# Two fused transformer layers on one core: another order of the second layer's work, and finer pieces of two steps of the first

## The chip, the core and the metric

The kernel runs on one core of a Trainium2 chip. The metric is the device time of one execution in microseconds (us). The kernel before takes 3481.59 us (median of three runs, 3481.34 to 3483.84).

## What is computed

Two layers, each of the form x = x + attention(norm(x)) + experts(norm(x)), on x of 4 batches x 1024 tokens x 128 channels, in float32. The second layer, cut to what matters here:

```python
xn = _layernorm(x, axis=-1)
x = x + _L1_attn_ref(xn, ...) + _L1_ffn_ref(xn, ...)

# attention: random features instead of a softmax over tokens, 16 heads of 8, 64 features
q_prime = _favorp(q, proj, is_query=True)      # exp(proj q - |q|^2/2 - max over features)
k_prime = _favorp(k, proj, is_query=False)     # the same with one maximum per head
out = (q_prime @ (k_prime^T v)) / clip(q_prime @ sum(k_prime), 0.01)

# experts: top 2 of 8, and one expert that every token passes
top_w, top_i = jax.lax.top_k(xf @ gate_w + gate_b, 2)
gw = softmax(top_w)
out = sum over e of combine[:, e] * (gelu(xf @ w1[e] + b1[e]) @ w2[e] + b2[e])
shared = gelu(xf @ ws1 + bs1) @ ws2 + bs2
```

The first layer has a softmax attention, and beside it an attention whose value and output projections are each a mixture of 8 experts for each of 8 heads; their gates are sigmoids of which the two largest are kept and divided by their sum.

## The kernel before, in words

One program, whose work is put by hand on five engines' instruction streams: SyncE (SP, plain DMAs), TensorE (PE, matmuls), VectorE (DVE), ScalarE (ACT) and GpSimd (POOL, which also issues the indirect DMAs). Each stream is in program order; semaphores tie them together. Float32 operands of the projections are split into an upper and a lower part, and `matmul3` (L90 to L92) makes one product of three matmuls. `lower` (L79, L80) makes the lower part: source minus upper part.

**Layer 0** (`layer0`, up to some 2700 us) runs 32 steps, 4 batches x 8 heads. In each step PE makes the head's expert values (L90 to L92 into a PSUM tile of the ring `m_ring`), which DVE multiplies by the gates (`m_vprod`, L1154), scores, probabilities, their transposes (L306) and the outputs (`m_oprod`, L1216 on DVE). Pieces of another batch's work are put between by `batch_work(i, place)` (L1385ff): among them `gates(b, part)`, which picks the two best experts for the next batch in 2 halves of 16 parts, one part at a place, in the steps s = 1 to 5 of a batch. Part 13 is a chain of five small operations on DVE (L1312 to L1316), each of which waits for the one before; part 14 is two multiplications of 128x512 (L1319, L1320). On POOL, `lower_wv` and `lower_wo` (L784 to L794) make the lower parts of each step's expert weights, 128x1024 in one instruction.

**Layer 1** (`main1`) goes by batches b = 0 to 3 and, in each, 18 slots u = 0 to 17; every engine's stream is the same double loop. A slot holds a piece of the batch's attention (`key_peaks` at u = 2 to 5, `query_peaks` u = 6 to 9, `key_features` u = 9 to 12, `query_features` u = 13 to 16, `project` at u = 17 and at u = 0 of the next batch). PE's results go to a ring of three PSUM tiles. Three other kinds of work are laid into the slots by tables:

- **The shared expert**: 8 units of 512 tokens, each two halves of the hidden layer (`hidden`, L90 to L92 with `m_xh,m_w`, then a GELU on ACT) and an output (`output`, L1889). Each batch does two, at u = 2, 4, 6 and 11, 12, 14.
- **The groups of the routed experts**: NG = 39 groups of 256 rows that go to one expert each. `group_slots()` gives each slot its group slots; the k-th turns group k's rows (L1912), and makes the output of group k-2 (L1933) and the hidden layer of group k-1 (L1922). They begin at slot 27 (batch 1, u = 9): 9 in batch 1, 27 in batch 2 (two in each even slot), 5 in batch 3. POOL fetches each group's weights by an indirect DMA (`fetch_weights`, L2403). Before, in batch 0, POOL sends each token's row to its two places in a list in DRAM (`send_rows`, L2391, 64 indirect DMAs of 128 rows), and after, in batch 3, it fetches each token's two answers (`fetch_answers`, L2414, another 64); `add_answers` on DVE (L2084) adds them to x, at u = 10 to 13, 15, 16 of batch 3 and, for the last two of eight, behind the loop. `store_out` on SP (L1687) stores 512 tokens' x when their answers are added.
- **Sums into x**: attention's projection, the experts' biases and the shared expert's output are made in PSUM, copied from there to SBUF (by ACT into `extra`, by DVE into `mixed`), and added to x on POOL (`add_attn` L2430, `add_biases` L2422, `add_mixed` L2383).

ACT and POOL split the batch's normalised input into `m_xh` (`upper_x`, `lower_x`); the shared expert reads it.

## Time and profile before

| | |
|---|---|
| median of three runs | 3481.59 us |
| the profiled execution | 3486.07 us |
| its span (first to last instruction) | 3484.3 us |
| mean granted TensorE clock | 0.944 |
| instructions | 49858 |
| busy: PE | 3086.6 us (89%) |
| busy: PE's weight loads (PEld) | 2108.5 us (61%) |
| busy: DVE | 2385.8 us (68%) |
| busy: POOL | 1823.9 us (52%) |
| busy: ACT | 1552.7 us (45%) |

The profile is one execution of the program. Busy time is time in which an engine has an instruction in work; instructions that only wait or issue a plain DMA are not counted. "Idle before" is the time for which the engine sat idle before a group of instructions, with what released it ("issue": nothing that the profile shows). A granted clock of 1.00 is 2.4 GHz, 0.50 is 1.2 GHz. The span and the time differ by 1.8 us, and the profiled execution is 4.5 us longer than the median.

### The profile page before, as it was taken

The numbers are of one execution on the slowest core, as the hardware profiler recorded it, in microseconds if no ns is written. First come the engines' busy times: TensorE is split into PE (matmuls) and PEld (weight loads), VectorE is DVE, ScalarE is ACT, GpSimd is POOL, SyncE is SP. The second block draws the span as 40 slices with busy tenths as digits, with TensorE's granted clock in tenths as the row PEclk, the third lists the DMA queues.
The fourth block names the chain that finished last, engine by engine and source line by source line (L and its number), as shares of the span: only waits on it lengthen the run. The fifth ranks groups of instructions, "written<-read, shape, count | busy, mean of one in ns | idle before, by whom it ended". The sixth has DMA issues, their size and how long they took to land. (4 is left out here: it accounts for less than half of the span.)

```text
span 3484.3 us, 49858 instructions
## 1 busy us (share of the span) xinstructions
PE 3086.6 (89%) x17486; PEld 2108.5 (61%) x17486; DVE 2385.8 (68%) x3698; ACT 1552.7 (45%) x2731; POOL 1823.9 (52%) x2090
## 2 busy tenths in 40 slices
PE   2899999999999999999999999999999257888863
PEld 1566666666665666666666666666666244667642
DVE  6778888887788887888888887877786331332222
ACT  1354544455554445455444454555545013444421
POOL 1466655566665666656656655665665154121134
PEclk6999999999999999999999999999999667999986
DMA  4000001000100000010001100100000220133211
GB/s 147 19 20 24 25 18 35 29 20 21 33 25 21 29 29 20 21 33 26 23 17 32 32 27 20 33 26 20 23 23 8 48 67 28 33 106 103 78 35 43
DMA packets 143148, 123.37 MB, mean 35 GB/s; under 512 B 28459, under 2 KB 123957, under 8 KB 142901
## 3 DMA queue, kind: packets, MB, share of 16 engines
q1 hardware_dynamic: 130884, 88.88, 9.0%
q0 software_dynamic: 9712, 28.93, 2.7%
q10 hardware_dynamic: 2304, 2.36, 0.4%
q8 instruction: 143, 2.34, 0.3%
q14 instruction: 105, 0.85, 0.1%
HBM read 91.56 MB, written 28.57 MB: 34 GB/s over the span
## 5 line engine op out<-in xcount | busy, mean ns | idle before, releaser
L1141 DVE TENSOR_REDUCE m_peaks<-m_ring 128x1 f32<-128x512 f32 x1024 | 652.8, 684 | 126.3 <-PE m_ring L265 119.2
L910 ACT ACTIVATE m_expA<-m_ring 128x512 f32<-128x512 f32 x1024 | 546.6, 600 | 421.8 <-PE m_ring L340 297.2
L801 POOL TENSOR_TENSOR m_vprod<-m_vprod 128x512 f32<-128x512 f32 x256 | 333.4, 1302 | 624.3 <-DVE m_vprod L1154 623.0
L810 POOL TENSOR_TENSOR m_oprod<-m_oprod 128x512 f32<-128x512 f32 x256 | 327.6, 1280 | 331.3 <-DVE m_oprod L1216 331.0
L318 PE MATMUL m_ring<-m_probT,m_vs 128*128 128x256 f32 x2048 | 465.8, 381 | 1.7 <-ACT m_probT L891 1.7
L891 ACT ACTIVATE m_probT<-m_ring 128x512 f32<-128x512 f32 x512 | 283.7, 600 | 366.7 <-PE m_ring L306 337.2
L318 PEld LDWEIGHTS m_ring<-m_probT,m_vs 128*128 128x128 f32 x2048 | 390.5, 191 | 59.9 <-ACT m_probT L891 2.2
L1154 DVE TENSOR_TENSOR m_vprod<-m_ring,m_gate 128x512 f32<-128x512 f32 x512 | 341.4, 687 | 78.1 <-POOL m_vs L803 54.9
L1184 DVE TENSOR_REDUCE m_neg<-m_wide 128x1 f32<-128x1024 f32 x256 | 312.6, 1221 | 104.3 <-PE m_wide L92 104.0
L1216 DVE TENSOR_TENSOR m_oprod<-m_ring,m_go 128x512 f32<-128x512 f32 x512 | 346.9, 688 | 30.0 <-PE m_ring L92 15.7
L881 ACT ACTIVATE m_prob<-m_wide,m_neg 128x1024 f32<-128x1024 f32 x256 | 287.8, 1124 | 104.4 <-DVE m_neg L1184 104.4
L306 PE MATMUL m_ring<-k_ident,m_prob 128*128 128x128 f32 x2048 | 277.2, 277 | 26.8 <-DVE m_peaks L1141 26.0
L306 PEld LDWEIGHTS m_ring<-k_ident,m_prob 128*128 128x128 f32 x2048 | 234.0, 142 | 93.0 <-issue 66.4
L355 PE MATMUL m_sums<-m_expA,m_v 128*32 128x512 f32 x2048 | 273.6, 606 | 1.5 <-ACT m_expA L910 1.4
L90 PE MATMUL m_ring<-m_wvs,m_xs 128*128 128x512 f32 x512 | 237.7, 464 | 34.4 <-DVE m_oprod L1216 23.5
L265 PE MATMUL m_ring<-m_ks,m_qs 32*128 32x512 f32 x1024 | 229.0, 502 | 33.3 <-DVE m_qs L1133 28.5
L90 PE MATMUL m_wide<-m_xs,m_yT 128*128 128x512 f32 x512 | 231.5, 452 | 9.2 <-DVE m_qs L1173 5.7
L340 PE MATMUL m_ring<-m_qs,m_ks 32*128 32x512 f32 x1024 | 217.4, 488 | 3.1 <-DVE m_vprod L1154 2.6
L90 PE MATMUL m_ring<-m_wos,m_ctxT 128*128 128x512 f32 x512 | 216.3, 422 | 0.7 <-ACT m_expA L910 0.6
L811 POOL TENSOR_TENSOR m_oprod<-m_oprod 128x256 f32<-128x256 f32 x256 | 197.3, 771 | 20.1
L92 PE MATMUL m_ring<-m_wvs,m_xs 128*128 128x512 f32 x512 | 206.1, 402 | 0.0
L91 PE MATMUL m_ring<-m_wvs,m_xs 128*128 128x512 f32 x512 | 205.6, 402 | 0.0
(289 smaller groups left out, 5496.5 us busy)
## 6 DMA issues: line engine op xcount, KB each, us to landing
m_wraw<-in_v_w SPq DMA_DIRECT2D x32, 512.0 KB, 4.1
m_qf<-q_dram SPq DMA_DIRECT2D x128, 128.0 KB, 2.7
m_wraw<-in_o_w SPq DMA_DIRECT2D x32, 512.0 KB, 4.0
q_dram<-m_kf SPq DMA_DIRECT2D x24, 256.0 KB, 4.3
m_xg<-listed SPq DMA_DIRECT2D x39, 128.0 KB, 2.1
answers<-m_yg SPq DMA_DIRECT2D x39, 128.0 KB, 1.8
listed<-m_oprod SPq DMA_DIRECT2D x9, 512.0 KB, 6.6
sums_dram<-m_sumsT ACTq DMA_DIRECT2D x128, 18.0 KB
```

The source lines that it names most:

```text
L90: pe.matmul(out, wh, xh, start=True, stop=False)
L306: last = pe.transpose(ps[:, c * P:(c + 1) * P], prob[t % 2][:, (4 * h + c) * P:(4 * h + c + 1) * P], ident[:, :])
L318: last = pe.matmul(ps[:, 0:2 * P], vs[n % 2][:, k, :], probT[g % 2][:, k, :], start=(k == 0), stop=(k == TPB - 1))
L801: vchain(pool.tensor_tensor(vprod[:, 0:512], vprod[:, 0:512], vprod[:, 512:1024], ALU.add))
L810: ochain(pool.tensor_tensor(op[:, 0:512], op[:, 0:512], op[:, 512:1024], ALU.add))
L881: act.activation(prob[t % 2][:, :], wide.home["scores", n, t][:, :], ACT.Exp, bias=neg[t % 2][:, :], accum_out=den[n % 2][:, t:t + 1]).the ...
L891: act.activation(probT[g % 2][:, 4 * h:4 * h + 4, (t % 2) * P:(t % 2 + 1) * P], ring.home["probT", n, t, h][:, :].rearrange("p (c q) -> p ...
L910: act.activation(expA[hh][:, c * 512:(c + 1) * 512], ring.home["scT", n, k, hh, c][:, :], ACT.Exp)\
L1141: v.tensor_reduce(peaks[:, t, hh, c:c + 1], ring.home["peaks", n, t, hh, c][:, :], AX.X, ALU.max)\
L1154: v.tensor_tensor(vprod[:, c * 512:(c + 1) * 512].rearrange("p (e d) -> p e d", e=4), ring.home["values", n, t, c][:, :].rearrange("p (e d ...
L1184: v.tensor_reduce(neg[t % 2][:, :], wide.home["scores", n, t][:, :], AX.X, ALU.max, negate=True)\
L1216: v.tensor_tensor(oprod[t % 2][:, c * 512:(c + 1) * 512].rearrange("p (e d) -> p e d", e=4), ring.home["outputs", n, t, c][:, :].rearrange ...
```

## The change

In layer 0, `lower_wv` and `lower_wo` become four instructions of 128x256 each, and `gates` has 2 x 19 parts: the chain of part 13 is spread over 13 to 16, what was 14 and 15 becomes 17 and 18, and the second half runs on into step s = 6. In layer 1:

- the group slots are spread evenly over slots 19 to 53 (batch 1, u = 1, to batch 2, u = 17): 41 over 35 slots, two in six of them;
- the shared expert's units are done four in batch 0 and four in batch 3, at u = 2 to 13, none in batches 1 and 2;
- sums into x are made by DVE directly from PSUM; the copies on ACT and DVE and the sums on POOL go. `divide(b, 1)` on DVE moves from the next batch's u = 0 to u = 17, ahead of the group;
- POOL sends the rows in one row at u = 1 to 16 of batch 0 and fetches the first five groups' weights behind them;
- the answers are fetched at u = 1, 3, ... 15 of batch 3 and added at u = 3, 5, ... 17; behind the loop only the last `add_attn` is left. `store_out` waits for both.

```diff
-FIRST_SLOT, SLOTS, NW = 27, 18, 5
-SHARED_HID = {2: (0, 0), 4: (0, 1), 11: (1, 0), 12: (1, 1)}
-SHARED_OUT = {6: 0, 14: 1}
-ANSWERS = {10: 0, 11: 1, 12: 2, 13: 3, 15: 4, 16: 5}
+SLOTS, NW = 18, 5
+UNIT_SLOTS = {2 + 3 * s + part: (s, part) for s in range(4) for part in range(3)}
+FETCH_SLOTS, ANSWER_SLOTS = {1 + 2 * q: q for q in range(8)}, {3 + 2 * q: q for q in range(8)}
...
-                    lower(pool, wvs[:, 1, :], wraw[:, :], wvs[:, 0, :]).then_inc(wv_ready, 1)
+                    for cols in (slice(256 * k, 256 * (k + 1)) for k in range(4)):
+                        last = lower(pool, wvs[:, 1, cols], wraw[:, cols], wvs[:, 0, cols])
+                    last.then_inc(wv_ready, 1)
...
-                    q, part = part // 16, part % 16
+                    q, part = part // 19, part % 19
...
+                    if part == 14:
                         gs(v.tensor_tensor(g_m[:, :], g_m[:, :], tiny[:, :].to_broadcast([P, 64]), ALU.max))
+                    if part == 15:
                         gs(v.reciprocal(g_m[:, :], g_m[:, :]))
                         gs(v.tensor_tensor(g_m[:, :], g_m[:, :], route[:, :].to_broadcast([P, 64]), ALU.mult))
+                    if part == 16:
...
-                    if s in (4, 5):
+                    if s in (4, 5) or s == 6 and place < 6:
                         gates(after, 16 + 8 * (s - 4) + place)
...
+    first, last = SLOTS + 1, 3 * SLOTS
-    for n in range(FIRST_SLOT, B * SLOTS):
-        for _ in range(2 if 2 * SLOTS <= n < 3 * SLOTS and n % 2 == 0 else 1):
-            if k < NG + 2:
-                at[n].append(k)
-                k += 1
+    for n in range(first, last):
+        for _ in range((NG + 2) * (n + 1 - first) // (last - first) - k):
+            at[n].append(k)
+            k += 1
...
+def unit_part(b, u):
+    if b in (0, B - 1) and u in UNIT_SLOTS:
+        s, part = UNIT_SLOTS[u]
+        s += 4 * (b > 0)
+        return s, part
+    return None, None
...
+                def add_biases(b, blk):
+                    u = 2 * b + blk
+                    xt = x[:, 4 * u:4 * u + 4, :].rearrange("p t d -> p (t d)")
+                    v.wait_ge(bias_made, u + 1)
+                    v.tensor_tensor(xt, xt, ring.home["bias", u][:, 0:512], ALU.add).then_inc(bias_added, 1)
+                    v.wait_ge(bias_added, u + 1)
...
-                            divide(b - 1, 1)
+                            add_attn(b - 1, 1)
                             keep_values(b)
...
+                        if u == 17:
+                            add_attn(b, 0)
+                            divide(b, 1)
                         for k in slots[SLOTS * b + u]:
                             keep_group(k)
                             keep_answers(k - 2)
-                        if b == B - 1 and u in ANSWERS:
-                            add_answers(ANSWERS[u])
-                divide(B - 1, 1)
-                add_answers(2 * B - 2)
-                add_answers(2 * B - 1)
+                        if b == B - 1 and u in ANSWER_SLOTS:
+                            add_answers(ANSWER_SLOTS[u])
+                add_attn(B - 1, 1)
```

**Layer 0, DVE, a step s = 3 of `batch_work`.** Of before; the names are `m_g_m` and `m_g_inv` for the gates' sums and reciprocals, `m_oprod` for the output's products, `m_neg` for the scores' maxima:

```order
L1278 SCALAR_TENSOR_TENSOR m_ks<-m_ks,m_split,m_kf 128x512 [waits m0_k_kept]
L1312 TENSOR_TENSOR m_g_m<-m_g_inv 128x64
L1313 TENSOR_TENSOR m_g_m<-m_g_m,m_tiny 128x64 [waits m0_gate_step]
L1314 RECIPROCAL m_g_m<-m_g_m 128x64 [waits m0_gate_step]
L1315 TENSOR_TENSOR m_g_m<-m_g_m,m_route 128x64 [waits m0_gate_step]
L1316 TENSOR_TENSOR m_g_inv<-m_g_inv,m_g_m 128x128 [waits m0_gate_step]
L1216 TENSOR_TENSOR m_oprod<-m_ring,m_go 128x512 [waits m0_go_ready,m0_x_added,m0_outputs_made,m0_gate_step]
L1184 TENSOR_REDUCE m_neg<-m_wide 128x1 [waits m0_probs_made,m0_scores_made]
```

The same place of the change, and the place one and two parts further on:

```order
L1284 SCALAR_TENSOR_TENSOR m_ks<-m_ks,m_split,m_kf 128x512 [waits m0_k_kept]
L1318 TENSOR_TENSOR m_g_m<-m_g_inv 128x64
L1222 TENSOR_TENSOR m_oprod<-m_ring,m_go 128x512 [waits m0_go_ready,m0_x_added,m0_outputs_made,m0_gate_step]
L1190 TENSOR_REDUCE m_neg<-m_wide 128x1 [waits m0_probs_made,m0_scores_made]
L1160 TENSOR_TENSOR m_vprod<-m_ring,m_gate 128x512 [waits m0_v_ready,m0_values_made,m0_gates_ready]
```

```order
L1147 TENSOR_REDUCE m_peaks<-m_ring 128x1 [waits m0_peaks_made] x3
L1320 TENSOR_TENSOR m_g_m<-m_g_m,m_tiny 128x64
L1147 TENSOR_REDUCE m_peaks<-m_ring 128x1 [waits m0_peaks_made,m0_gate_step]
L1160 TENSOR_TENSOR m_vprod<-m_ring,m_gate 128x512 [waits m0_v_ready,m0_values_made] x2
L1190 TENSOR_REDUCE m_neg<-m_wide 128x1 [waits m0_probs_made,m0_scores_made]
L1322 RECIPROCAL m_g_m<-m_g_m 128x64
L1323 TENSOR_TENSOR m_g_m<-m_g_m,m_route 128x64 [waits m0_gate_step]
L1160 TENSOR_TENSOR m_vprod<-m_ring,m_gate 128x512 [waits m0_v_ready,m0_values_made,m0_gate_step]
```

Of the chain of five, one is left in front of the output's product; the others stand each before a later operation on a PSUM tile that PE waits for.

**Layer 1, POOL, batch 0.** Of before, from the last of the weights' fetches (`m_wg`) through the rows' sends (`listed`):

```order
L2403 DMA m_wg<-in_experts,m_weight_rows 128x1028 [waits m1_weights_loaded1]
L2403 DMA m_wg<-in_experts,m_weight_rows 128x1028 [waits m1_weights_loaded0]
L2391 DMA listed<-m_rows,m_place 9984x128 x4
L2422 TENSOR_TENSOR k_x<-k_x,m_extra 128x512 [waits m1_biased_made]
L2391 DMA listed<-m_rows,m_place 9984x128 [waits m1_bias_added]
L2391 DMA listed<-m_rows,m_place 9984x128 x11
L2383 TENSOR_TENSOR k_x<-k_x,m_mixed 128x512 [waits m1_mixed_made]
L2391 DMA listed<-m_rows,m_place 9984x128 [waits m1_x_mixed]
L2391 DMA listed<-m_rows,m_place 9984x128 x11
L2377 TENSOR_TENSOR m_squares<-m_qT 128x1024 [waits m1_kd_made,m1_qT_kept]
L2391 DMA listed<-m_rows,m_place 9984x128 x4
L2422 TENSOR_TENSOR k_x<-k_x,m_extra 128x512 [waits m1_biased_made]
```

Of the change, from the batch's start:

```order
L2386 TENSOR_TENSOR m_squares<-m_kT 128x1024 [waits m1_kT_kept]
L2400 DMA listed<-m_rows,m_place 9984x128 [waits m1_ranked]
L2400 DMA listed<-m_rows,m_place 9984x128 x31
L2391 TENSOR_TENSOR m_squares<-m_qT 128x1024 [waits m1_kd_made,m1_qT_kept]
L2400 DMA listed<-m_rows,m_place 9984x128 [waits m1_loaded]
L2400 DMA listed<-m_rows,m_place 9984x128 x31
L2410 DMA m_wg<-in_experts,m_weight_rows 128x1028 x2
L2410 DMA m_wg<-in_experts,m_weight_rows 128x1028 [waits m1_weights_loaded0]
```

The sends now begin at once when the places are known, nothing but `square_q` (`m_squares<-m_qT`) stands between them, and the weights' fetches come behind all 64.

**Layer 1, POOL, batch 3.** Of before, the program's last rows (`m_rows<-answers` are the fetches of answers, eight to an `add_answers`):

```order
L2383 TENSOR_TENSOR k_x<-k_x,m_mixed 128x512 [waits m1_mixed_made]
L2414 DMA m_rows<-answers,m_place 128x128 [waits m1_answers_added,m1_x_mixed]
L2414 DMA m_rows<-answers,m_place 128x128 x7
L2414 DMA m_rows<-answers,m_place 128x128 [waits m1_answers_added]
L2414 DMA m_rows<-answers,m_place 128x128 x7
L2430 TENSOR_TENSOR k_x<-k_x,m_extra 128x512 [waits m1_out_kept]
L2430 TENSOR_TENSOR k_x<-k_x,m_extra 128x512 [waits m1_out_kept,m1_attn_added]
L2414 DMA m_rows<-answers,m_place 128x128 [waits m1_answers_added,m1_attn_added]
L2414 DMA m_rows<-answers,m_place 128x128 x7
L2414 DMA m_rows<-answers,m_place 128x128 [waits m1_answers_added]
L2414 DMA m_rows<-answers,m_place 128x128 x7
```

Of the change, from the start of batch 3 (two more such pairs of rows follow, and nothing else):

```order
L2386 TENSOR_TENSOR m_squares<-m_kT 128x1024 [waits m1_qs_made,m1_kT_kept]
L2421 DMA m_rows<-answers,m_place 128x128 [waits m1_y_stored]
L2421 DMA m_rows<-answers,m_place 128x128 x15
L2421 DMA m_rows<-answers,m_place 128x128 [waits m1_answers_added]
L2421 DMA m_rows<-answers,m_place 128x128 x7
L2421 DMA m_rows<-answers,m_place 128x128 [waits m1_answers_added]
L2421 DMA m_rows<-answers,m_place 128x128 x7
L2391 TENSOR_TENSOR m_squares<-m_qT 128x1024 [waits m1_kd_made,m1_qT_kept]
L2421 DMA m_rows<-answers,m_place 128x128 [waits m1_answers_added]
L2421 DMA m_rows<-answers,m_place 128x128 x7
L2421 DMA m_rows<-answers,m_place 128x128 [waits m1_answers_added]
L2421 DMA m_rows<-answers,m_place 128x128 x7
```

The fetches move from the second half of the batch and the time behind it to the whole batch, and stand behind no sum.

## Rows read from the trace of the kernel before

**Rows 1.** The page: PE's busy tenths in 40 equal slices of the span.

```profile
PE   2899999999999999999999999999999257888863
```

**Rows 2.** Windows of layer 0: stretch, length, busy us (x instructions), clock, DMA share, GB/s.

```profile
280.00:360.00 80.00, 79.60 (x428) 54.00 (x424) 65.07 (x100) 41.56 (x76) 49.72 (x59) 1.00 0.08 22
440.00:520.00 80.00, 72.38 (x374) 47.95 (x374) 66.02 (x95) 35.74 (x66) 47.10 (x57) 0.96 0.05 15
```

**Rows 3.** Waits of PE from 200 to 2600 us: total, times, longest.

```profile
PE m_ring L306 <- DVE m_peaks L1141: 26.0, 13, 2.4
PE m_ring L90 <- DVE m_oprod L1216: 23.5, 13, 4.3
```

**Rows 4.** Timeline of DVE, 444 to 476 us: start, length, what.

```profile
444.49 1.29 DVE L1312 TENSOR_TENSOR m_g_m<-m_g_inv 128x64 f32<-128x64 f32 x1
...
449.25 0.69 DVE L1216 TENSOR_TENSOR m_oprod<-m_ring,m_go 128x512 f32<-128x512 f32 x1
...
473.23 2.39 DVE L1319 TENSOR_TENSOR m_g_one<-m_g_one,m_g_inv 128x512 f32<-128x512 f32 x1
```

**Rows 5.** Timeline of PE at the same places.

```profile
450.08 0.77 PE L90 MATMUL m_ring<-m_wvs,m_xs 128*128 128x512 f32 x1 [4.25 <-DVE m_oprod L1216]
477.09 1.83 PE L306 MATMUL m_ring<-k_ident,m_prob 128*128 128x128 f32 x8 [2.41 <-DVE m_peaks L1141]
```

**Rows 6.** Timeline of POOL at 472, and one DVE line's ns (min/median/max).

```profile
472.69 2.38 POOL L80 TENSOR_TENSOR m_wos<-m_wraw,m_wos 128x1024 fp32r<-128x1024 f32 x1
...
L1319 DVE TENSOR_TENSOR m_g_one<-m_g_one,m_g_inv x8: 691/2382/2405, 58.8 to 1957.6; 128x512 f32<-128x512 f32 x8
```

**Rows 7.** Windows of layer 1, one a batch, as in rows 2.

```profile
2789.40:2955.30 165.90, 107.14 (x733) 69.75 (x734) 42.79 (x60) 37.20 (x42) 79.56 (x77) 0.71 0.15 48
2955.30:3077.80 122.50, 107.47 (x917) 77.50 (x916) 36.01 (x47) 59.86 (x80) 20.41 (x16) 0.94 0.15 46
3077.80:3284.60 206.80, 180.56 (x1432) 144.84 (x1431) 54.81 (x87) 92.13 (x161) 39.22 (x37) 0.98 0.35 104
3284.60:3484.30 199.70, 114.61 (x856) 78.64 (x855) 57.47 (x106) 43.68 (x62) 73.36 (x74) 0.76 0.14 39
```

**Rows 8.** Windows of u = 0 to 8 in batches 1 and 2.

```profile
2955.30:2994.40 39.10, 30.31 (x231) 22.08 (x230) 20.36 (x21) 10.56 (x13) 7.59 (x5) 0.87 0.03 8
3077.80:3176.00 98.20, 82.23 (x602) 69.78 (x602) 34.93 (x51) 31.99 (x72) 20.80 (x20) 0.98 0.40 119
```

**Rows 9.** Timeline of PE: two groups in a slot, and the boundary after batch 2.

```profile
3164.41 1.95 PE L1933 MATMUL m_ring<-m_wg,m_hg 128*128 128x128 f32 x16
3169.75 2.05 PE L1933 MATMUL m_ring<-m_wg,m_hg 128*128 128x128 f32 x16 [1.44 <-ACT m_hg L2299]
...
3288.33 1.13 PE L1868 MATMUL m_ring<-m_woT,m_oT 128*128 128x128 f32 x8 [3.71 <-DVE m_oT L2162]
```

**Rows 10.** Timeline of PE in batch 1: half a hidden layer, and an output.

```profile
2962.78 0.48 PE L90 MATMUL m_ring<-m_xh,m_w 128*128 128x512 f32 x1
...
2964.35 1.15 PE L1736 MATMUL m_ring<-m_proj,m_kT 32*128 32x256 f32 x16
...
2975.95 3.81 PE L1889 MATMUL m_ring<-m_w,m_hT 128*128 128x128 f32 x32
```

**Rows 11.** Timeline of POOL: a send, and the last fetch of answers.

```profile
2836.03 0.97 POOL L2391 DMA_INDIRECT listed<-m_rows,m_place  x1 [0.30 <-issue]
...
3475.04 0.94 POOL L2414 DMA_INDIRECT m_rows<-answers,m_place  x1 [0.30 <-issue]
```

**Rows 12.** Windows beside sends and beside answers, as in rows 2.

```profile
2845.00:2850.00 5.00, 0.38 (x4) 0.41 (x8) 2.81 (x4) 0.00 (x0) 3.87 (x4) 0.50 0.12 39
3370.00:3375.00 5.00, 1.24 (x3) 0.86 (x3) 0.00 (x0) 0.00 (x0) 3.77 (x4) 0.50 0.33 90
```

**Rows 13.** A wait of PE in batch 0, 2789.4 to 2960 us.

```profile
PE m_ring L1736 <- DVE m_weight_rows L2058: 9.2, 1, 9.2
```

**Rows 14.** Timeline of DVE at the end.

```profile
3477.67 2.31 DVE L2084 SCALAR_TENSOR_TENSOR k_x<-m_rows,m_shares,k_x 128x128 f32<-128x128 f32 x8 [7.70 <-DMA m_rows<-answers,m_place]
```

More of the change, by code:

```diff
@@ L792, in lower_wo @@
                     pool.wait_ge(wo_upper, n + 1)
-                    lower(pool, wos[:, 1, :], wraw[:, :], wos[:, 0, :]).then_inc(wo_ready, 1)
+                    for cols in (slice(256 * k, 256 * (k + 1)) for k in range(4)):
+                        last = lower(pool, wos[:, 1, cols], wraw[:, cols], wos[:, 0, cols])
+                    last.then_inc(wo_ready, 1)
                 def sum_values(n, t):
@@ L1457, in _ @@
                     normalise(1, q, 1)
-                for part in range(32):
+                for part in range(38):
                     gates(0, part)
@@ L1608, in main1 @@
         hT = m.sbuf("hT", [P, HT, 512])
-        mixed = [m.sbuf(f"mixed{k}", [P, 4, D]) for k in range(2)]
-        cT, extra = m.sbuf("cT", [EM + 2, 512]), m.sbuf("extra", [P, 4, D])
+        cT = m.sbuf("cT", [EM + 2, 512])
         answers = nc.dram_tensor("answers", (NG * GROUP, D), F32, kind="Internal").ap()
@@ L1870, in project, with hidden @@
                     last.then_inc(out_made, 1)
-                def hidden(b, blk, k):
-                    if b == 0 and blk == 0 and k == 0:
+                def hidden(s, k):
+                    if s == 0 and k == 0:
                         pe.wait_ge(w_split, 2)
-                    j = 2 * (2 * b + blk) + k
+                    if k == 0 and s % 2 == 0:
+                        pe.wait_ge(x_split, s // 2 + 1)
+                    j = 2 * s + k
                     ps = claim(("hid", j), gelu_done, j + 1)
@@ L1963, in _ @@
                                 count_places()
-                        if u in SHARED_HID:
-                            hidden(b, *SHARED_HID[u])
-                        if u in SHARED_OUT:
-                            output(b, SHARED_OUT[u])
+                        s, part = unit_part(b, u)
+                        if part == 2:
+                            output(s)
+                        elif s is not None:
+                            hidden(s, part)
                         if 2 <= u < 6:
@@ L2163, in divide, with mix, add_attn @@
                                            op0=ALU.add, op1=ALU.mult).then_inc(o_divided, 1)
[L2165 to L2171 removed]
+                def mix(s):
+                    xt = x[:, 4 * s:4 * s + 4, :].rearrange("p t d -> p (t d)")
+                    v.wait_ge(mo_made, s + 1)
+                    v.tensor_tensor(xt, xt, ring.home["mo", s][:, 0:512], ALU.add).then_inc(x_mixed, 1)
+                    v.wait_ge(x_mixed, s + 1)
+                def add_biases(b, blk):
[4 more added lines that the diff above has]
+                    v.wait_ge(bias_added, u + 1)
+                def add_attn(b, c):
+                    if b < 0:
+                        return
+                    u = 2 * b + c
+                    xt = x[:, 4 * u:4 * u + 4, :].rearrange("p t d -> p (t d)")
+                    v.wait_ge(out_made, u + 1)
+                    v.tensor_tensor(xt, xt, ring.home["out", b, c][:, 0:512], ALU.add).then_inc(attn_added, 1)
+                    v.wait_ge(attn_added, u + 1)
                 for b in range(B):
@@ L2179, in _ @@
                             rank_tokens()
-                        if u in SHARED_OUT:
-                            mix(b, SHARED_OUT[u])
+                        s, part = unit_part(b, u)
+                        if part == 2:
+                            mix(s)
+                        if u == 3:
+                            add_biases(b, 0)
+                        if u == 10:
+                            add_biases(b, 1)
                         if 2 <= u < 6:
@@ L2328, in _ @@
                             keep_combine(b, 0)
-                        if u in SHARED_HID:
-                            gelu(b, *SHARED_HID[u])
-                        if u == 3:
-                            keep_biases(b, 0)
+                        s, part = unit_part(b, u)
+                        if part in (0, 1):
+                            gelu(s, part)
                         if u == 8:
```

138 lines of the change are left out of this document (39 added, 99 removed).

## The prediction

> **What bounds the kernel now.** I read the page's slices first, then windows, then waits, then timelines. In the slices PE is busy nine tenths or more up to some 2700 us, and then at 2 to 9 tenths [rows 1]: layer 0 is bound by PE, layer 1 by something that changes from batch to batch. A clean window of layer 0 has 79.60 us of PE in 80; one in which DVE makes the next batch's gates has 72.38, at a clock of 0.96 [rows 2]. The list of PE's waits says for what: 26.0 us in 13 waits for DVE's peaks and 23.5 in 13 for DVE's output products [rows 3]. On the timeline, DVE starts the gates' chain of five at 444.49, and only at 449.25 comes to the product [rows 4] for which PE has idled 4.25 us [rows 5]. At 473.23 a multiplication of two SBUF tiles takes 2.39 us [rows 4], and PE waits 2.41 behind it [rows 5]; that line takes 691 ns at the least and 2382 in the median, and at 472.69 POOL had begun a lower part of 2.38 us [rows 6]. In layer 1, batches 0 and 3, PE runs at clocks of 0.71 and 0.76 and is busy 107 and 115 us of 166 and 200; batch 2 has 181 in 207, with 1432 matmuls, some 35 in 5 us [rows 7]. Beside POOL's sends and fetches of answers PE gets 4 and 3 matmuls into 5 us, at clock 0.50 [rows 12].
>
> **Layer 0.** In each of the three batches whose gates are made inside the loop I counted seven gaps of PE: 4.25 and 1.8 behind the two chains of five, 2.4 twice behind the stretched multiplication (the first of each is in [rows 5]), 1.8 behind another of its kind, 0.95 and 0.6. That is 14.2 us a batch, 43 in all, of the 49.5 in the two wait lines [rows 3]. One operation of the chain keeps its place (1.29 us here), so 4.25 loses 3.4, and the second chain 1.4. The multiplication ended at 475.62, 0.55 after POOL's instruction (472.69 + 2.38): it seems to have stood until that ended, and then taken its own 0.7. With POOL's pieces of a quarter it would stand some 0.7 at most, not 1.7, and the place behind which PE waited 2.4 now holds only a small operation: 2 x 2.3 and 1.4 go. Together 10.8 of 14.2. Late next is step 4's first place: the two multiplications (1.4 to 3.1 us) now stand ahead of the query's split, where 0.7 us stood and PE has some 0.8 to spare: 0 to 1.6 back. Net 10 x 3 = 30, and of the clock's dip (0.96 over 80 us [rows 2], some 3 us a batch) a third, 3. I take **-33**; bounds -10 (only the chains) and -45 (all gaps and part of the dips). POOL's pieces cost it some 0.7 us more per 128x1024, 64 times; this hides in POOL's idle half, and costs up to 45 us if that cover is gone.
>
> The Trainium skill, "SBUF — State Buffer", section "Who interferes with whom", has this as an exclusive lock: a DVE instruction with two SBUF inputs contends with a GpSimd instruction that reads SBUF, and who starts first holds the ports for the whole instruction. If the two shared the port instead, DVE's would stay long as long as POOL has pieces to do, and the 2 x 2.3 and the 1.4 would stay where a two-input operation still meets them: -33 would be about -18. The trace agrees with the lock (0.55 us from POOL's end to DVE's).
>
> **A clean batch.** Slots u = 0 to 8 without groups take 39.1 us, with one unit of the shared expert [rows 8]; the rest of batch 1, 122.5 - 39.1 = 83.4, has nine groups and a unit [rows 7]. In batch 2 the first nine slots, with nine groups in first and five in second place, take 98.2 [rows 8]. A second group costs 3169.75 - 3164.41 = 5.3 [rows 9], so a first one (98.2 - 39.1 - 5 x 5.3) / 9 = 3.6, the rest of it lying in PE's idle time. Attention with two units and no group is then 122.5 - 9 x 3.6 = 90. A unit is two halves of 1.57 and an output of 3.81 [rows 10]: 6.9 at most; I take 6.
>
> **Batches 1 and 2.** First groups go from 27 to 35 (8 x 3.6 = 29), second ones from 9 to 6 (-16), four units go (-24). Moving the division of a batch's second half ahead of the group takes most of the 3.7 us that PE waits at the boundary [rows 9], twice, some -5. Sum **-16**; bounds -30 (a first group costs 2) and 0 (the units were half hidden and the boundary stays).
>
> **Batch 0.** It has 166 - 90 = 76 us over a clean batch: 9 for the ranking [rows 13], and 67 beside 64 sends of 0.97 + 0.30 us [rows 11], 82 us in all: 0.82 us lost a us. The sends keep count and price; they come in one stretch from the moment the places are known, 32 ahead of the queries' squares instead of 28, five weights and two sums. Two more units cost 2 x 6: **+12**; bounds 0 (PE idles 59 us there [rows 7]) and +25 (twice as long at clock 0.50). The weights' fetches behind the sends have half a batch before the first group, and hide.
>
> **Batch 3.** It has 200 - 90 = 110 over a clean batch: five groups (18), the time behind the attention with the last 16 answers and their adds (28, ending as [rows 11, 14]), so 64 us lost beside 48 answers of 1.25 us, 1.06 a us. With all 64, 80 us, beside the batch at a rate between batch 0's and this, 0.9, that is 72; an end of 6 (a sum and two stores); two more units 12: 90 + 90 = 180, **-20**; bounds -7 (at 1.06) and -45 (at 0.55: answers spread over slots where PE waits anyway).
>
> **Sums into x.** DVE takes on 24 of 0.69 us (the product from PSUM of that shape [rows 4]) and loses 8 copies; it is busy 36 to 57 us a batch [rows 7], so 11 us hide there, unless the wait for PE at u = 3 and 10 holds its later maxima: 0 to 2 us a batch, inside the bounds.
>
> **The sum.** -33 + 12 - 16 - 20 = -57 on the profiled execution's 3486.1, which stands 4.5 above the median; against the median of 3481.6 that is **3424 us**.
>
> **The rivals.**
> 1. *Layer 0's gaps only move.* Each gate operation still stands ahead of something that PE waits for, at more places than before. For it: the 0.8 us of slack. Against: PE is at 79.60 in 80 elsewhere, so most places have slack. -8 in place of -33: 3449.
> 2. *Starved twice (slower).* If PE's 3 or 4 matmuls in 5 us [rows 12] hold for all of the one long stretch of sends, a us lost a us, batch 0 is 90 + 9 + 82 + 12 = 193, +27. In batch 3 an add of answers stands in DVE's stream at every second slot; if each holds the later maxima, and so PE's ring, for the 7.7 us that such an add waited [rows 14], eight are 62, of which some 30 lie beside what the fetches cost anyway: 90 + 72 + 6 + 12 + 32 = 212, +12. With -16, and layer 0 at half, -16: +7, 3489. It decides when PE's rate beside the indirect DMAs stays under some 5 matmuls in 5 us throughout. Against: batch 0's mean loss was 0.82.
> 3. *The units fill idle time.* PE idles 59 and 85 us in those two batches; if the units run in it, batch 0 is 0 and batch 3 -45: -33 - 16 - 45 = -94, 3388.
> 4. *The indirect DMAs cost PE nothing*, and what it lost was the old order's waits. Batch 0 would be 90 + 9 + 12 = 111, batch 3 90 + 12 + 6 = 108: -33 - 55 - 16 - 92 = -196, 3286. The 5 us windows speak against it [rows 12].
>
> The fourth is what the Trainium skill gives in the same section: DMA never contends with a compute engine, and PE waits on nobody. By that rule the windows beside sends would look like those of batch 2. The trace does not agree: 3 matmuls against 35.
>
> **Chances.** Forecast 0.56, rival 1 0.15, rival 2 0.09, rival 3 0.17, rival 4 0.03. The forecast's own range, with its bounds taken against each other, is about 3395 to 3452. For 8 in 10 the range goes from 3375, past rival 3, to 3465, past rival 1. A measurement of this kernel can tell some 0.2%, 7 us. Faster by more: 0.88; the same: 0.04; slower: 0.08 (the two from rival 2 and the worst of rival 1).
>
> **What would show it.** Right: no wait of PE over 2 us behind the output's product between 440 and 680; lower parts in four instructions of about 0.75 us; batch 1 near 148 and batch 2 near 169 us; batch 0 near 178, with its sends in one stretch; batch 3 near 180, with nothing but a sum and stores behind its attention. Wrong: gate windows of layer 0 still at 72 to 75 of 80; PE in batch 3 waiting for DVE while DVE waits for answers; batch 0 over 190.

## The result and the profile after

The change takes 3418.61 us (median of 8 runs) where the kernel before takes 3481.98 beside it: a ratio of 0.9816 (95% interval 0.9806 to 0.9827), 63 us less. The profiled execution takes 3415.97 us, its span is 3414.2 and its mean granted clock 0.951.

The page's slices and windows of the change, as in [rows 1, 2, 7]; the first window is a gate window of layer 0, the others are layer 1's batches 0 to 3:

```profile
PE   2899999999999999999999999999999256798967
...
440.00:520.00 80.00, 78.63 (x418) 52.70 (x417) 68.63 (x103) 41.19 (x75) 51.28 (x64) 1.00 0.08 22
2732.20:2931.30 199.10, 119.72 (x821) 76.97 (x822) 45.99 (x65) 39.54 (x46) 72.34 (x72) 0.74 0.13 41
2931.30:3081.70 150.40, 131.75 (x1098) 100.24 (x1097) 48.79 (x70) 72.59 (x114) 22.17 (x20) 0.97 0.30 91
3081.70:3247.40 165.70, 146.74 (x1204) 114.29 (x1203) 51.43 (x76) 75.86 (x125) 22.14 (x20) 0.97 0.28 87
3247.40:3414.20 166.80, 109.45 (x820) 72.71 (x818) 55.42 (x103) 38.38 (x45) 64.41 (x66) 0.81 0.14 39
```

Here a batch begins with the first matmul of its projections. [rows 7] cut before's batches 2 and 3 about 5 us earlier; with the same mark everywhere, read from the timelines, the two profiled executions stand so:

| us | before | change | difference | predicted |
|---|---|---|---|---|
| layer 1 begins | 2789.4 | 2732.2 | -57.2 | -33 |
| batch 0 | 165.9 | 199.1 | +33.2 | +12 |
| batches 1 and 2 | 333.9 | 316.1 | -17.8 | -16 |
| batch 3 | 195.1 | 166.8 | -28.3 | -20 |
| span | 3484.3 | 3414.2 | -70.1 | -57 |

(The two profiled executions lie 70 us apart, the medians 63.) The sum is near the forecast; two of its terms, layer 0 and batch 0, are each more than 20 us off, and against each other. Layer 0 gave 57 us and layer 1 in all only 13, because batch 0 lost 33. How batch 0 lost them is the main question.

**Layer 0.** Where the first of the chains and its product stood [rows 4, 5], DVE now has one small operation; timeline of DVE, then of PE:

```profile
445.99 1.29 DVE L1318 TENSOR_TENSOR m_g_m<-m_g_inv 128x64 f32<-128x64 f32 x1
447.32 0.69 DVE L1222 TENSOR_TENSOR m_oprod<-m_ring,m_go 128x512 f32<-128x512 f32 x1
```

```profile
448.16 0.47 PE L92 MATMUL m_ring<-m_wvs,m_xs 128*128 128x512 f32 x1 [0.82 <-DVE m_oprod L1222]
```

4.25 us of PE's wait have become 0.82. The two wait lines of [rows 3] are now, over the same 200 to 2600 us:

```profile
PE m_ring L92 <- DVE m_oprod L1222: 8.0, 10, 1.3
...
PE m_ring L308 <- DVE m_peaks L1147: 2.3, 9, 0.4
```

26.0 and 23.5 us have become 2.3 and 8.0. All of PE's waits in that stretch come to 28.0 us, before to 70.8. That is 43 us, and layer 0 gave 57. The rest fits the clock. Windows of before right behind such gaps (the same columns; the clock stands third from the end):

```profile
450.00:453.00 3.00, 2.92 (x10) 1.93 (x10) 1.76 (x2) 1.20 (x2) 0.12 (x1) 0.50 0.00 0
1102.00:1109.00 7.00, 5.91 (x20) 2.58 (x20) 5.67 (x9) 1.21 (x2) 3.02 (x6) 0.52 0.01 2
```

I found seven such stretches in before, 25 us in all, each behind a gap of 2.4 to 4.3 us: at 0.50 to 0.56, half of that, some 12.5 us, is lost. In the change these seven are gone; the gate window shown above has 1.00. An eighth, at 2163 in before with a wait of 5.75 us, stands in the change too, at 2110 with one of 4.13. The waits' 43 and these 12.5 are some 55 of the 57; the clock's share is worked out from the windows, and no run tests it alone.

**Batch 0.** The 64 sends stand in two stretches without a pause, 2751.2 to 2791.6 and, with the first weights' fetches, 2819.4 to 2862.1. Windows of the change in them, and one 9 us behind the first:

```profile
2755.00:2760.00 5.00, 3.06 (x27) 2.00 (x25) 0.56 (x1) 1.26 (x2) 3.83 (x4) 0.84 0.15 52
2780.00:2785.00 5.00, 0.00 (x0) 0.00 (x0) 0.00 (x0) 0.00 (x0) 3.78 (x5) 0.50 0.15 52
2800.00:2805.00 5.00, 4.59 (x27) 2.98 (x30) 2.73 (x3) 1.90 (x4) 0.00 (x0) 0.67 0.00 0
2850.00:2855.00 5.00, 1.26 (x3) 0.56 (x2) 0.00 (x0) 0.00 (x0) 3.78 (x5) 0.50 0.15 52
```

Beside the first sends PE makes 27 matmuls in 5 us; later in the stretch PE, DVE and ACT do nothing at all. The timelines show how it ends: on PE the shared expert's output, the last matmul and the next one; on POOL the send that ends the stretch and `square_q`; on DVE the sum.

```profile
2763.32 6.60 PE L1908 MATMUL m_ring<-m_w,m_hT 128*128 128x128 f32 x32 [4.89 <-DVE m_peaks L2120]
...
2774.68 0.37 PE L1754 MATMUL m_ring<-m_proj,m_kT 32*128 32x256 f32 x1 [1.64 <-issue]
...
2797.26 0.80 PE L92 MATMUL m_ring<-m_xh,m_w 128*128 128x512 f32 x1 [22.20 <-DVE k_x L2186]
```

```profile
2790.58 0.95 POOL L2400 DMA_INDIRECT listed<-m_rows,m_place  x1 [0.30 <-issue]
2817.36 1.89 POOL L2391 TENSOR_TENSOR m_squares<-m_qT 128x1024 f32<-128x1024 f32 x1 [25.84 <-PE m_ring L1778]
```

```profile
2796.51 0.69 DVE L2186 TENSOR_TENSOR k_x<-k_x,m_ring 128x512 f32<-128x512 f32 x1 [32.21 <-remote]
```

The wait list would put 22.20 us down to DVE's sum, and so to the move of the sums onto DVE. But PE had made the shared expert's output that the sum reads by 2769.9, and DVE, with nothing else to do, began it only at 2796.51, 5 us behind the last send. The sum is not the cause; it is the first thing to move again. In the second stretch PE's waits are for "issue", the profile's word for nothing that it shows:

```profile
2852.74 0.58 PE L1791 MATMUL m_ring<-m_proj,m_kT 32*128 32x256 f32 x1 [2.22 <-issue]
2854.85 0.58 PE L1794 MATMUL m_ring<-m_pick,m_kshT 32*128 32x256 f32 x1 [1.52 <-issue]
2857.65 0.58 PE L1794 MATMUL m_ring<-m_pick,m_kshT 32*128 32x256 f32 x1 [2.22 <-issue]
```

**The end.** The last fetch is issued at 3382.93, 31 us before the end, and the program ends with the last add of answers and one sum of 0.69 us: the tail of [rows 11, 14] is gone.

### The profile page after: what moved, and what is told of

Read it like the earlier page. It is cut to its first block and busy times, and to the rows that moved or that the text cites. A ratio compares the mean times of both kernels' runs of the same rounds, so it can differ in the third digit from the quotient of the medians.

```text
span 3414.2 us, 50039 instructions
## 1 busy us (share of the span) xinstructions
PE 3073.5 (90%) x17486; PEld 2095.3 (61%) x17486; DVE 2354.3 (69%) x3714; ACT 1546.1 (45%) x2717; POOL 1831.5 (54%) x2258
## 5 line engine op out<-in xcount | busy, mean ns | idle before, releaser
L92 PE MATMUL m_ring<-m_wvs,m_xs 128*128 128x512 f32 x512 | 235.1, 459 | 19.7 <-POOL m_wvs L82 11.5
L94 PE MATMUL m_ring<-m_wvs,m_xs 128*128 128x512 f32 x512 | 203.8, 398 | 0.0
L93 PE MATMUL m_ring<-m_wvs,m_xs 128*128 128x512 f32 x512 | 203.3, 397 | 0.0
```

The costliest lines, as they stand in the source:

```text
L92: pe.matmul(out, wh, xh, start=True, stop=False)
```

## The experiments

Diffs are against the change where nothing else is said. The theory at first: layer 0 gave what the table shows, and the unbroken stretches of sends took part of it back.

**1 and 2. Each layer alone.** Before with the change's `lower_wv`, `lower_wo`, `gates` and their calls; and the reverse, before with the change's `main1` and its tables. Both diffs are against before, and cut.

```diff
-                    lower(pool, wvs[:, 1, :], wraw[:, :], wvs[:, 0, :]).then_inc(wv_ready, 1)
+                    for cols in (slice(256 * k, 256 * (k + 1)) for k in range(4)):
...
-                    q, part = part // 16, part % 16
+                    q, part = part // 19, part % 19
```

```diff
-FIRST_SLOT, SLOTS, NW = 27, 18, 5
+SLOTS, NW = 18, 5
+UNIT_SLOTS = {2 + 3 * s + part: (s, part) for s in range(4) for part in range(3)}
...
-                sp.wait_ge(answers_added, 4 * (q + 1))
+                sp.wait_ge(answers_added, q + 1)
```

> The edits of layer 0 alone (POOL's lower parts in four pieces, the gates in 19 parts), layer 1 as before. In the profile of the change layer 1 begins 57 us earlier than before. If that is layer 0's own gain, this kernel takes 3482 - 57 = 3425 us, with the change's layer 1 worth only some 10 more. If the prediction's term was right (-33) and the rest comes from how layer 1 is prepared, it takes some 3449.

> The edits of layer 1 alone, layer 0 as before. If the two parts add up, the change's 63 us less 57 leaves 3482 - 6 to - 13, 3469 to 3476 us, with batch 0 some 33 us longer than before, batch 3 33 shorter and batches 1 and 2 together 13 shorter. If layer 1 was worth the predicted 24, it takes 3458.

Measured: layer 0 alone 0.983 (0.9813 to 0.9848), layer 1 alone 0.9975 (0.9963 to 0.9987). In the profile layer 0 alone starts layer 1 at 2732.8, as the change does; layer 1 alone has batches of 194.9, 152.0, 165.7 and 170.1 us. So about 59 of the 63 us are layer 0's, and the whole rebuilding of layer 1 is worth 5 (0.983 less 0.9816) to 9 (1 less 0.9975).

**3 and 4. Layer 0's two parts.** The gates spread, the lower parts in one piece; and the lower parts in four, the gates in 16 parts.

```diff
-                    for cols in (slice(256 * k, 256 * (k + 1)) for k in range(4)):
-                        last = lower(pool, wvs[:, 1, cols], wraw[:, cols], wvs[:, 0, cols])
-                    last.then_inc(wv_ready, 1)
+                    lower(pool, wvs[:, 1, :], wraw[:, :], wvs[:, 0, :]).then_inc(wv_ready, 1)
...
```

```diff
-                    q, part = part // 19, part % 19
+                    q, part = part // 16, part % 16
...
-                    if s in (4, 5) or s == 6 and place < 6:
+                    if s in (4, 5):
...
```

> The change with POOL's lower parts in one instruction of 128x1024 again; the gates stay in 19 parts. If the spread chain of small operations closed most of PE's gaps, and the pieces only shortened the multiplications' stretch (1 to 1.7 us a time, three times a batch in three batches, and a few such gaps elsewhere), it takes 3419 + 10 to 20 = 3429 to 3439 us. If the pieces do nothing, 3419; if the pieces are the gain and the spread moves the waits only, 3450 or more.

> The change with layer 0's gates in 16 parts as before; POOL's lower parts in four pieces, layer 1 as in the change. Without the pieces the change takes 3436, without layer 0's edits 3477. If pieces and spread close different gaps, the pieces alone are worth the same 18 to 24 us, and this takes 3477 - 21 = 3456. If the pieces need the spread (DVE's chain of five is longer when POOL has more instructions in work), it takes 3465 or more; if they overlap, 3445 or less.

Measured: spread alone 0.9873 (0.9845 to 0.9901), pieces alone 0.9895 (0.9879 to 0.9912). Their layer 1 begins at 2756.5 and 2760.5, where layer 1 alone had 2791.6 and the change 2732.2: 35 us for the spread, 31 for the pieces, 59 for both, so they overlap by 7. PE's wait lists from 200 to 2600 us, of the spread alone and of the pieces alone:

```profile
PE m_ring L308 <- DVE m_peaks L1143: 21.1, 13, 1.8
...
PE m_ring L92 <- DVE m_oprod L1218: 8.0, 10, 1.3
```

```profile
PE m_ring L92 <- DVE m_oprod L1222: 23.5, 13, 4.3
...
PE m_ring L308 <- DVE m_peaks L1147: 9.8, 13, 1.4
```

The spread closes most of the gaps behind the products (23.5 to 8.0), the pieces most of those behind the peaks (26.0 to 9.8). The stretched multiplication of [rows 6] has a median of 691 ns with the spread alone too:

```profile
L1324 DVE TENSOR_TENSOR m_g_one<-m_g_one,m_g_inv x8: 677/691/693, 60.4 to 1976.7; 128x512 f32<-128x512 f32 x8
```

There it is the move to another place that takes it out of POOL's way. The quarter pieces, which were the prediction's reason, do it too: alone, with the multiplication at its old place, they bring it to 734 ns (rows in the next section).

**5. No sends.** The 64 indirect DMAs of `send_rows` are left out, and SP's waits for them, so that the list holds nothing that was sent.

```diff
-                        sp.wait_ge(rows_sent, 512)
+                        sp.wait_ge(loaded, 16 * n_loads)
...
-                sp.wait_ge(rows_sent, 1024)
...
-                    for q in range(2):
-                        pool.indirect_dma_start(listed[:, :], bass.IndirectOffsetOnAxis(place[:, q, t:t + 1], 0),
-                                                rows[:, t % 16, :], None).then_inc(rows_sent, 16)
```

> The change without the 64 indirect DMAs that send the rows to the groups' list (the groups compute on the list's fill). Theory (while POOL issues indirect DMAs without a pause, every engine gets few instructions): batch 0 falls from 199 us to about 111 (attention with four units 102, ranking 9), the whole to some 3330. Rival (the two more units of the shared expert and the sums on DVE cost the time, beside a low clock): batch 0 stays over 150, the whole over 3365.

**6. No answers.** The 64 indirect DMAs of `fetch_answers` are left out, and DVE's waits for them; the adds add what stands in `rows`.

```diff
-                    v.wait_ge(answers_loaded[q % 2], 128 * (q // 2 + 1))
+                    v.wait_ge(rows_sent, 1024)
...
-                            pool.indirect_dma_start(rows[:, 8 * (q % 2) + 2 * (t % 4) + c, :], None, answers[:, :],
-                                                    bass.IndirectOffsetOnAxis(place[:, c, t:t + 1], 0))\
-                                .then_inc(answers_loaded[q % 2], 16)
```

> The change without the 64 fetches of answers (the sums add what stands in the rows' buffer). The prediction had 72 us for them in batch 3. Then batch 3 falls from 167 us to some 108, the whole to 3360. If eight at a time, with a wait after each eight, they cost less than sends in stretches of 32, as the paced sends did (30 us for 64), batch 3 falls to some 130 and the whole to 3382.

Measured, one run each: 3349.85 and 3368.32 us. Windows of batch 0 without sends, and of batch 3 without answers:

```profile
2733.80:2861.40 127.60, 100.86 (x822) 71.12 (x822) 45.96 (x65) 39.46 (x46) 10.95 (x8) 0.86 0.08 23
```

```profile
3251.90:3366.40 114.50, 91.39 (x819) 62.73 (x818) 55.30 (x103) 38.18 (x45) 3.79 (x2) 0.95 0.07 21
```

With the same matmuls batch 0 is 71.5 us shorter (199.1 to 127.6) and batch 3 52.3 (166.8 to 114.5). These are the prices of 64 sends and 64 answers in this order, with the waits for them. What is left is more than expected: 127.6 us for 111, and 114.5 for 108.

**7. Units as before.** The shared expert again two units a batch, at their old slots, in the change.

```diff
-    if b in (0, B - 1) and u in UNIT_SLOTS:
-        s, part = UNIT_SLOTS[u]
-        s += 4 * (b > 0)
-        return s, part
+    at = {2: (0, 0), 4: (0, 1), 6: (0, 2), 11: (1, 0), 12: (1, 1), 14: (1, 2)}
+    if u in at:
+        s, part = at[u]
+        return 2 * b + s, part
```

> The change with the shared expert's units two to a batch again, in the slots of before; all else as in the change. If a unit costs 6 us wherever it stands, 3419 us, with batches 0 and 3 some 12 shorter and 1 and 2 some 12 longer each. If units beside sends and answers are nearly free (they run while PE would wait), batches 0 and 3 stay and the whole is 3419 + 24 = 3443. If they cost twice as much beside them (clock 0.50), the whole is 3395.

Measured: 0.9826 (0.9797 to 0.9856), the change's time. Batches of 190.4, 163.3, 174.0 and 164.0: the two units fewer take 8.7 and 2.8 off batches 0 and 3, the two more add 12.9 and 8.3 to batches 1 and 2. By these profiles, one each, a unit costs 4.4 and 1.4 us where the indirect DMAs are, and 6.5 and 4.2 beside the groups. The first two are rough: kernels of these experiments with the change's whole layer 1 (1, 3, 4 and the change) have 194.9 to 202.0 us in batch 0 and 160.0 to 170.1 in batch 3.

**8 to 10. Pauses between the sends.** First, before each slot's four sends of batch 0, from u = 3 on, POOL waits for a result of the slot before:

```diff
+                        if b == 0 and 3 <= u < 7:
+                            pool.wait_ge(k_max, 2 * (u - 2))
+                        if b == 0 and 7 <= u < 11:
+                            pool.wait_ge(q_max, 2 * (u - 6))
...
```

> The change with a wait ahead of each slot's four sends: POOL waits until DVE's or ACT's last result of the slot before is there, so that the 64 sends come in fours. If each send costs the other engines its own 1.27 us wherever it stands, batch 0 stays at about 199 and the whole at 3419. If the loss comes only from long stretches without a pause (in the change PE ran at its full rate for the first 20 us of the stretch), batch 0 falls by 30 to 60 us and the whole to 3360 to 3390.

Measured: 0.9705 (0.9686 to 0.9723), batch 0 157.8 us, 41 less than the change with the same sends. Next, four single waits instead, at the places where before's sums stood on POOL, with `square_q` behind 28 sends:

```diff
-                        if u == 9:
+                        if u == (9 if b else 8):
                             square_q(b)
...
+                        if b == 0 and u == 2:
+                            pool.wait_ge(bias_added, 1)
+                        if b == 0 and u == 5:
+                            pool.wait_ge(x_mixed, 1)
...
```

> The change with POOL made to wait, between its sends of batch 0, at the counts where its sums stood before: for the first biases' sum after 4 sends, the first unit's after 16, the squares of the queries after 28, the second biases' after 32, the fourth unit's after 48. Theory: the sums that the change took from POOL had cut the sends into stretches of 4 to 16 with pauses, and the change lost those; then batch 0 falls from 199 us to 165 to 180, the whole to 3385 to 3400. Rival: the place of the sends in the batch matters, not the pauses; then batch 0 stays at 190 to 200, the whole at 3415 to 3420.

Measured: 0.9774 (0.9758 to 0.9791), batch 0 188.4, only 11 us less, outside what I expected. The sums come earlier in the change than the sends that now waited for them, so most of the waits were already met: the trace has stretches of 4, 24, 4, 16 and 18. The expectation failed on the places; the result goes with the length of the stretches.

Third, one tile (two sends) behind each of 32 results, and in batch 3 the answers in fours, each four behind the last result of the slot before:

```diff
-                        if b == 0 and 1 <= u < 17:
-                            send_rows(2 * u - 2)
-                            send_rows(2 * u - 1)
+                        if b == 0 and 2 <= u < 18:
+                            for t in (2 * u - 4, 2 * u - 3):
+                                reached(0, t)
+                                send_rows(t)
...
-                        if b == B - 1 and u in FETCH_SLOTS:
-                            fetch_answers(FETCH_SLOTS[u])
+                        if b == B - 1 and 1 <= u < 17:
+                            if 3 <= u < 11:
+                                reached(b, 2 * u - 5)
+                            if 11 <= u:
+                                reached(b, 2 * u - 3)
+                            fetch_answers((u - 1) // 2, (u - 1) % 2)
```

> The change with finer pacing: in batch 0 one token tile (two sends) behind each of the 32 results of DVE's maxima and ACT's exponentials, so that no stretch of sends is over some 5 us; in batch 3 the answers' fetches in fours, each behind the last result of the slot before. If the loss grows with the length of a stretch, batch 0 goes from 158 us (sends in stretches of 16 and 12) to 128 to 145, batch 3 from 167 to under 155, and the whole to 3340 to 3365. If what is left is a price for each DMA, batch 0 stays at 158 and the whole at some 3380.

Measured: 0.9617 (0.959 to 0.9644), batch 0 153.9 and batch 3 141.4 us. Batch 0 is nearer to the 158 of a price for each DMA than to the 128 to 145 of the other expectation.

**11. A bare pause.** Waits for results slow the sends as well as parting them. So here POOL waits for nothing, but after every four sends and every four answers multiplies an unused tile by itself and waits for that:

```diff
+                def pause():
+                    pool.tensor_tensor(idle[:, :], idle[:, :], idle[:, :], ALU.mult).then_inc(paused, 1)
+                    rested.append(None)
+                    pool.wait_ge(paused, len(rested))
...
                             send_rows(2 * u - 1)
+                            pause()
...
+                            fetch_answers((u - 1) // 2, (u - 1) % 2)
+                            pause()
```

> The change with a fixed pause on POOL (one multiplication of 128x1024 in a tile of its own, some 1.9 us) behind each four sends and behind each four fetches of answers, and no other wait added. In the traces PE keeps its full rate for the first eight or so indirect DMAs of a stretch and stands still from then to some 4 us behind the last. If a short pause clears what builds up, batch 0 falls from 199 us to 130 to 145 and batch 3 from 167 to 120 to 135, the whole to 3315 to 3345. If two us are too short to clear it, or the loss is a price for each DMA, batch 0 stays over 155 and batch 3 over 140, the whole over 3350.

Measured: 3322.68 us, 0.9539 (0.952 to 0.9557), the fastest of all; batch 0, 147.5, is a little over the range expected. Timeline of POOL and windows of it, batch 0, batch 3, and 5 us in the middle of the sends:

```profile
2789.93 1.91 POOL L2429 TENSOR_TENSOR m_idle<-m_idle 128x1024 f32<-128x1024 f32 x1
2792.12 1.01 POOL L2402 DMA_INDIRECT listed<-m_rows,m_place  x1 [0.28 <-POOL m_idle L2429]
```

```profile
2733.10:2880.60 147.50, 107.44 (x822) 73.83 (x822) 45.98 (x64) 39.46 (x46) 102.21 (x87) 0.82 0.14 46
3196.90:3325.50 128.60, 96.50 (x820) 65.81 (x818) 60.67 (x103) 38.30 (x45) 96.33 (x82) 0.91 0.19 51
2825.00:2830.00 5.00, 4.57 (x57) 2.92 (x56) 0.00 (x0) 2.55 (x3) 4.07 (x5) 1.00 0.15 52
```

The last row has the DMA share and the 52 GB/s of the frozen windows of the change, and 57 matmuls at full clock in place of 0 and 3. So it is not the amount that the sends move in such a window which stops the engines. Nor is it their mean pace: from the first of the 64 to the last they take 108 us in the change and 114 here; in experiments 8 to 10 they take 124, 135 and 119, and cost more.

Of the 19.9 us that the sends still cost batch 0, 10.9 are one wait of PE for `square_q`, which stands behind sends and pauses on POOL. The wait list says "issue", but on the timelines of POOL and PE the matmul begins as the squares end:

```profile
2812.95 1.89 POOL L2393 TENSOR_TENSOR m_squares<-m_qT 128x1024 f32<-128x1024 f32 x1
```

```profile
2814.95 2.04 PE L1846 MATMUL m_ring<-m_squares,m_half 128*128 128x512 f32 x2 [10.93 <-issue]
```


| kernel | longest stretches of sends | sends cost batch 0 (over 127.6) | answers cost batch 3 (over 114.5) |
|---|---|---|---|
| change | 32, 34 | 71.5 | 52.3 |
| four waits | 24, 16, 18 | 60.8 | |
| a wait a slot | 16, 12, 12 | 30.2 | |
| a wait a tile | 12, 8, 8 | 26.3 | 26.9 |
| a pause after four | 4 | 19.9 | 14.1 |

The stretches are those of the sends; the answers of the change come in 16, 8, 8, 16, 8 and 8, those of "a wait a tile" in at most 12, with the pause in fours.

**12. The pause in the old order.** Layer 0 of the change, before's layer 1, and the same pauses between its sends and all but its last 16 answers (diff against before):

```diff
                     for t in range(4 * q, 4 * q + 4):
+                        if t % 2 == 0 and q < 6:
+                            pause()
...
                                 send_rows(t)
+                            pause()
```

> Layer 0 of the change, layer 1 in the order of before, with the same fixed pause on POOL behind each four sends and ahead of each four fetches of answers (but the last sixteen, behind the loop). With the order of before and no pause it took 3424, with the order of the change and pauses 3323, without pauses 3419. If the change's order is worth what the prediction's terms gave once the freezes are gone (two units a batch fewer in batches 1 and 2, the answers beside the attention and not behind it), this stays 25 to 45 us above, 3350 to 3368. If the pauses alone are the gain and the order is worth nothing, it takes 3315 to 3330.

Measured: 0.9817 (0.98 to 0.9833); the same kernel without pauses had 0.983 (0.9813 to 0.9848). Neither expectation held: batch 0 is 150.9 us instead of 160.8, batch 3 196.2 instead of 195.2. In batch 3 the pauses make eight fetches take 14 us, and the old order adds answers at slots that follow each other; timeline of DVE, then of PE:

```profile
3339.23 2.32 DVE L2092 SCALAR_TENSOR_TENSOR k_x<-m_rows,m_shares,k_x 128x128 f32<-128x128 f32 x8 [11.75 <-DMA m_rows<-answers,m_place]
```

```profile
3342.29 1.09 PE L1816 MATMUL m_ring<-k_ident,m_kvs 128*128 128x128 f32 x4 [34.22 <-DVE m_mixed L2178]
```

DVE stands in the add, and PE's ring behind DVE. The freeze is gone and a wait on the answers has its place. The change's order, with the answers over the whole batch, brings little itself but is what lets the pauses pay: about 96 us on the change (3418.6 to 3322.7), 5 to 10 on the old order, where the two intervals overlap.

## Why the prediction held in its sum and missed in its terms

That the sum came near is luck: layer 0 gave 24 us more than its term and batch 3 8 more, and batch 0 took 21 more.

- **Layer 0, -33: mis-sized, -57 measured.** The mechanism was the one named: the chain off the product's place, the multiplications out of POOL's lower parts. Too small were the clock's part (a third of the dips, 3 us, where some 12.5 came back) and the gaps' part (30 us net, where PE's waits fell by 43: those for the peaks from 26.0 to 2.3, for the products from 23.5 to 8.0, the others by 3.6). The 0 to 1.6 us a batch that were to come back behind step 4 did not show: between 440 and 680 no wait of PE is over 1.0 us. Even the outer bound of -45 was passed, and with PE's waits down from 70.8 to 28.0 us "layer 0's gaps only move" fell.
- **The lock held.** The forecast let the quarter pieces shorten the multiplication's stand behind POOL. In the change it has also moved, and in its new place it has 691 ns with whole pieces too (experiment 3). But the pieces alone (experiment 4) leave it in its old place, and tell the two readings of [rows 6] apart; timelines of DVE and of POOL's four pieces, and the line's ns (min/median/max):

```profile
474.49 0.74 DVE L1325 TENSOR_TENSOR m_g_one<-m_g_one,m_g_inv 128x512 f32<-128x512 f32 x1
475.16 1.22 DVE L1326 TENSOR_TENSOR m_g_other<-m_g_other,m_g_inv 128x512 f32<-128x512 f32 x1
```

```profile
473.95 0.73 POOL L82 TENSOR_TENSOR m_wos<-m_wraw,m_wos 128x256 fp32r<-128x256 f32 x1
474.65 1.18 POOL L82 TENSOR_TENSOR m_wos<-m_wraw,m_wos 128x256 fp32r<-128x256 f32 x1
475.80 1.85 POOL L82 TENSOR_TENSOR m_wos<-m_wraw,m_wos 128x256 fp32r<-128x256 f32 x2
```

```profile
L1325 DVE TENSOR_TENSOR m_g_one<-m_g_one,m_g_inv x8: 692/734/756, 60.0 to 1935.6; 128x512 f32<-128x512 f32 x8
```

The multiplication ends 0.55 us behind POOL's first piece (475.23 against 474.68), as in before behind the whole instruction, though POOL goes on with its pieces to 477.65. So it stood for one instruction of POOL and not for all its pieces, as the other reading would have it. POOL's next piece takes 1.18 us instead of 0.73: it stands in its turn, and ends 0.60 behind the multiplication. The rule of the Trainium skill, "SBUF — State Buffer", "Who interferes with whom", an exclusive lock, agrees with these rows. In the change POOL's pieces take about the 0.75 us forecast:

```profile
L82 POOL TENSOR_TENSOR m_wos<-m_wraw,m_wos x128: 718/732/1184, 150.9 to 2613.0; 128x256 fp32r<-128x256 f32 x128
```

- **Batches 1 and 2, -16: right**, -17.8 measured, 150.4 and 165.7 us where 148 and 169 were forecast.
- **Batch 0, +12: this step failed**, +33.2 measured, outside its bound of +25, and with 199.1 us over the 190 that was to show it wrong. The units' 12 were some 9 (experiment 7); the failed step is that "the sends keep count and price". I took 0.82 us lost a us of sends as a rate that goes on with the sends. It is not a rate: a stretch costs little at first and nearly all of its time later, so its length sets the price (experiments 8 to 11). Before had stretches of 4 to 16, cut by POOL's sums and its waits for them; the change took those sums away from POOL as a saving, and with them the pauses. That exactly these pauses had kept before cheaper was not shown: experiment 9, meant for it, missed their places. The rival "starved twice" came nearest for batch 0 (193), and was far off for batch 3 (212).
- **Batch 3, -20: mis-sized**, -28.3. The answers cost 52.3 us, not 72; the rest is 114.5, where 108 was put. DVE's waits for answers, 60.0 us before, are off the list.
- **"The DMAs cost PE nothing"** fell as the engines stand still in the change's own trace; the rule of the Trainium skill, in the same section, that DMA never contends with a compute engine would, taken for all that a DMA can cost an engine, put batch 0 near the 127.6 of the kernel without sends, not at 199.1. Whether SBUF's ports have a part in the standstill no run shows. With pauses the same transfers cost 19.9 us, over half of it a plain wait: most of what they cost is how they follow each other.
- **"The units fill idle time"** is true of batch 3 and in part of batch 0, as far as the rough 1.4 and 4.4 us a unit go; its 3388 was missed as batch 0 came out 33 us over its place and batch 3 17, against 24 that layer 0 gave more.

## What to carry to other kernels

An operation that leaves a queue may have been the only pause between DMA issues there: before taking it away, read on the timeline how long the issues behind it then run on. When several engines stop at once and the releaser is "issue", or something that had long been done, look at what one other queue does without a break; a two-microsecond filler after every four issues tests it in one run. And a gap is worth its own length and, where one follows, the slow stretch behind it, so count both from the windows.

## What was not expected of the hardware

- Indirect DMAs issued back to back by POOL (one each 1.27 us) leave PE at 27 matmuls in 5 us beside the first few, then stop PE, DVE and ACT alike, 0 instructions in 5 us, until some 5 us behind the last one. Laid over the sends of the table, a stretch costs about 1 us for each DMA beyond its first eight, over some 20 us that stay with none; that is a fit, up to 7 us off, not a mechanism, and the answers do not follow it.
- A pause of POOL of 1.9 us after every four removes it, at the same number of sends and the same 52 GB/s within the four.
- The few matmuls of a frozen stretch start 2.1 or 2.8 us apart (2852.74, 2854.85, 2857.65, 2860.45).
- What inside the chip stands still stays open. No run tells whether the issue of instructions, their fetch or the semaphores wait on the indirect DMAs, and other lengths of the pause were not tried.
